# Operands of VectorE's chunk products copied into PSUM by ScalarE in four groups of chunks

### What does this kernel compute?

```python
def step(S, inp):
    q_t, k_t, v_t, a_t, b_t = inp
    Sk = jnp.einsum('bhij,bhj->bhi', S, k_t)
    a = a_t[..., None, None]
    b = b_t[..., None, None]
    S = a * (S - b * Sk[..., :, None] * k_t[..., None, :]) + b * v_t[..., :, None] * k_t[..., None, :]
    o = jnp.einsum('bhij,bhj->bhi', S, q_t)
    return (S, o)
...
h = h + _L0_attn_ref(_layernorm(h, axis=-1), ...)
h = h + _L0_ffn_ref(_layernorm(h, axis=-1), ...)
```

### What was edited?

ScalarE copies the solved keys and `kend` of four groups of chunks into PSUM banks 1, 2, 5 and 6, two copies for each group. From the second chunk of such a group on (up to four chunks fit), `prod` and `terms` read the copy. TensorE's later use of those banks waits for the `terms` that read them, and its idle matmuls (`warm`) write bank 3 instead of 5. The chunks with copies are 4 and 5, 7 and 8 of tile 0, and 1 and 2, 4, 5 and 6 of tile 1: nine of the 16 that follow the first.

```diff
+CELL_BANK = {(0, 1): 1, (0, 2): 2, (1, 0): 5, (1, 1): 6}
+CELL_GROUPS = tuple(CELL_BANK)
+CELL_MOST = 512 // (2 * C * DH)
+CELLS_AT = {(0, 3): (0, 1), (0, 6): (0, 2), (1, 0): (1, 0), (1, 3): (1, 1)}
...
+def cell_end(i, grp):
+    a, b = GROUPS[i][grp]
+    return min(b, a + CELL_MOST)
...
+        def cell_operands(i, grp):
+
+            a, b = GROUPS[i][grp][0], cell_end(i, grp)
+            at = (b - a) * C * DH
+            keys, ends = (bank[CELL_BANK[i, grp]][:, n * at:(n + 1) * at] for n in range(2))
+            return (keys.rearrange("p (n c j) -> p n c j", c=C, j=DH), ends.rearrange("p (n j c) -> p n j c", j=DH, c=C))
...
             def first_up(u):
                 if u < UP_BANKS:
 
+                    pe.wait_ge(dve_terms, CHUNKS[0])
                     pe.wait_ge((act_qsq, act_ksq, act_v)[u], TILES)
...
                     pe.wait_ge(dve_PQ, TILES * C)
+                    pe.wait_ge(dve_terms, CHUNKS[0] + cell_end(1, 1))
...
-                    pe.matmul(bank[5][:, 0:P], mean_w[:], mean_w[:], start=True, stop=True)
+                    pe.matmul(bank[3][:, 0:P], mean_w[:], mean_w[:], start=True, stop=True)
...
+            def cells(i, grp):
+
+                a, b = GROUPS[i][grp][0], cell_end(i, grp)
+                keys, ends = cell_operands(i, grp)
+                if (i, grp) in DVE_SOLVES:
+                    act.wait_ge(dve_X, (DVE_SOLVES.index((i, grp)) + 1) * (C - 1))
+                else:
+                    act.wait_ge(pool_X, (POOL_SOLVES.index((i, grp)) + 1) * (C - 1))
+                act.wait_ge(pool_kend, group_no(i, grp) + 1)
+                act.wait_ge(dve_PQ, (i + 1) * C)
+                act.activation(keys, X[i][:, a:b, :, ROWS:], ACT.Copy).then_inc(act_cells, 1)
+                act.activation(ends, kend[i][:, a:b], ACT.Copy).then_inc(act_cells, 1)
...
                     decay(0, c)
+                if (0, c) in CELLS_AT:
+                    cells(*CELLS_AT[0, c])
...
                 decay(1, c)
+                if (1, c) in CELLS_AT:
+                    cells(*CELLS_AT[1, c])
...
+                keys, ends = X[i][:, c, :, ROWS:], kend[i][:, c]
+                if (i, grp) in CELL_BANK and not first and c < cell_end(i, grp):
+                    n = c - GROUPS[i][grp][0]
+                    keys, ends = (ap[:, n] for ap in cell_operands(i, grp))
+                    if n == 1:
+                        dve.wait_ge(act_cells, 2 * CELL_GROUPS.index((i, grp)) + 2)
...
                     dve.tensor_tensor(prod[:, :, :, 0:DH], S[:, g].unsqueeze(2).to_broadcast(shape),
-                                      X[i][:, c, :, ROWS:].unsqueeze(1).to_broadcast(shape), ALU.mult)\
+                                      keys.unsqueeze(1).to_broadcast(shape), ALU.mult)\
...
                 dve.tensor_tensor(terms[:, :, :, 0:C], W[i][:, c].unsqueeze(2).to_broadcast(shape),
-                                  kend[i][:, c].unsqueeze(1).to_broadcast(shape), ALU.mult)\
+                                  ends.unsqueeze(1).to_broadcast(shape), ALU.mult)\
```

More of the change, by code:

```diff
@@ L296, in fused_block @@
                              "pe_last_down", "pe_h1"))
-        (act_sq, act_rstd, act_k, act_q, act_v, act_ksq, act_qsq, act_lane_rstd, act_guard, act_tanh, act_gate, act_neg,
+        (act_sq, act_rstd, act_k, act_q, act_v, act_ksq, act_qsq, act_lane_rstd, act_guard, act_cells, act_tanh, act_gate, act_neg,
          act_decay, act_sums, act_turned, act_t9, act_hs, act_h1) = (
             sem(n) for n in ("act_sq", "act_rstd", "act_k", "act_q", "act_v", "act_ksq", "act_qsq", "act_lane_rstd",
-                             "act_guard", "act_tanh", "act_gate", "act_neg", "act_decay", "act_sums", "act_turned", "act_t9",
+                             "act_guard", "act_cells", "act_tanh", "act_gate", "act_neg", "act_decay", "act_sums", "act_turned", "act_t9",
                              "act_hs", "act_h1"))
```

### What does the profiler show before the change?

The page is one execution under the profiler, slowest core; times in us unless marked ns, Lnnn a source line. Parts: engine busy times, 40 slices in busy tenths (PEclk is TensorE's granted clock), DMA queues, the critical chain, the costliest instruction groups (busy, mean ns, idle before and its releaser), DMA issues.

```text
span 132.1 us, 2544 instructions; the slowest of 8 cores (130.4 to 132.1 us)
## 1 busy us (share of the span) xinstructions
PE 91.6 (69%) x924; PEld 84.7 (64%) x924; DVE 96.7 (73%) x223; ACT 28.2 (21%) x84; POOL 68.9 (52%) x125
## 2 busy tenths in 40 slices
PE   6956969231200006994998879779969799999991
PEld 6945959230100006993997758678959699899970
DVE  0003473599999999999999997999999952374252
ACT  3001353041010221122121132454300011161200
POOL 3000232599849998979977997433299700100000
PEclk9999999955555555899999999999999999999999
DMA  3993245775369899100000000000500000000001
GB/s 85 240 276 111 51 74 117 166 195 125 144 181 310 285 355 357 45 0 2 0 0 5 0 0 2 0 5 2 201 0 0 5 0 17 27 5 0 0 0 40
DMA packets 10679, 11.32 MB, mean 86 GB/s; under 512 B 6956, under 2 KB 9132, under 8 KB 10412
## 3 DMA queue, kind: packets, MB, share of 16 engines
q1 hardware_dynamic: 9548, 9.79, 26.4%
q10 hardware_dynamic: 1120, 1.39, 3.5%
HBM read 9.91 MB, written 1.27 MB: 85 GB/s over the span
## 4 chain that ended last, share of the span: by engine, by line
POOL 31%; PE 23%; DVE 17%; issue 13%; DMA 10%; ACT 1%; SPq 1%; POOLq 0%; DVEq 0%
PE bank L445 17%; POOL read L1047 11%; DMA patch_room<-w_patch 6%; POOL read L1055 5%; PE bank L639 4%; POOL pool_room L344 3%; DMA wq_room<-comb_d 3%; POOL X L351 3%; DVE prod L1267 2%; DVE S L1289 2%; POOL heads_room L1064 2%; DMA comb_d<-comb 2%; DVE W L1273 2%; POOL qdec L1018 1%; POOL rstd L944 1%
## 5 line engine op out<-in xcount | busy, mean ns | idle before, releaser
L1047 POOL TENSOR_TENSOR read<-S,qdec 128x256 f32<-128x256 f32 x32 | 23.1, 734 | 10.0 <-DVE terms L1282 7.1
L445 PE MATMUL bank<-read,cst 128*128 128x128 f32 (+1 forms) x120 | 15.6, 294 | 18.4 <-POOL read L1055 18.4
L445 PEld LDWEIGHTS bank<-read,cst 128*128 128x128 f32 x120 | 15.2, 210 | 18.8 <-issue 16.7
L687 PE MATMUL bank<-mean_w 128*128 128x128 f32 x100 | 14.3, 304 | 1.1 <-DVE mean_w L1112 1.1
L687 PEld LDWEIGHTS bank<-mean_w 128*128 128x128 f32 x100 | 13.5, 217 | 1.2 <-DVE mean_w L1112 1.1
L944 POOL TENSOR_TENSOR rstd<-vare,minus_half 72x2 f32<-72x2 f32 (+1 forms) x4 | 3.0, 743 | 21.6 <-DVE vare L1139 21.5
L1267 DVE TENSOR_TENSOR prod<-S,X 128x512 f32<-128x512 f32 x16 | 13.8, 860 | 0.3
L1289 DVE TENSOR_REDUCE S<-terms 128x128 f32<-128x640 f32 x16 | 13.0, 812 | 0.2
L1282 DVE TENSOR_TENSOR terms<-W,kend 128x512 f32<-128x512 f32 x16 | 12.5, 783 | 0.1
L445 PE MATMUL bank<-x,wu 128*128 128x144 f32 (+1 forms) x80 | 10.7, 285 | 1.9 <-ACT heads_room L873 1.6
L837 ACT ACTIVATE terms<-S,gam 128x128 f32<-128x128 f32 x15 | 7.9, 526 | 19.1 <-DVE S L1289 19.1
(11 more groups left out here) (126 smaller groups left out, 167.1 us busy)
## 6 DMA issues: line engine op xcount, KB each, us to landing
wu<-w_up SPq DMA_DIRECT2D x1, 2048.0 KB, 11.6
wd<-w_down SPq DMA_DIRECT2D x1, 2048.0 KB, 18.4
wq_room<-comb_d SPq DMA_DIRECT2D x1, 648.0 KB, 4.3
patch_room<-w_patch ACTq DMA_DIRECT2D x2, 256.0 KB, 4.7
wsu<-w_shared_up SPq DMA_DIRECT2D x1, 512.0 KB, 12.3
patch_room<-patches SPq DMA_DIRECT2D x3, 144.0 KB, 5.5
kin<-k_d SPq DMA_DIRECT2D x1, 384.0 KB, 4.6
qin<-q_d SPq DMA_DIRECT2D x1, 384.0 KB, 3.4
```

Of the source, the lines that this page charges most:

```text
L445: mm = pe.matmul(dst, l, r, start=(n == 0), stop=(n == len(pairs) - 1))
L687: pe.matmul(bank[5][:, 0:P], mean_w[:], mean_w[:], start=True, stop=True)
L1047: pool.tensor_tensor(read[:, c, dims], S[:, g, :, dims].rearrange("p r j -> p j r").unsqueeze(3) .to_broadcast([P, half, ROWS, C]), qdec[i ...
```

### What were the times without the change?

| | |
|---|---|
| median of 3 runs (134.15 to 135.82) | 135.53 us |
| the profiled execution | 134.29 us |
| its span on the slowest core | 132.1 us (cores 130.4 to 132.1) |
| VectorE busy | 96.7 us (73%), 223 instructions |
| GpSimd busy | 68.9 us (52%), 125 |
| ScalarE busy | 28.2 us (21%), 84 |
| TensorE busy | 91.6 us (69%), 924 |
| VectorE busy from 55 to 68 us | 12.69 of 13.00 us |
| GpSimd busy from 55 to 68 us | 11.33 of 13.00 us |
| `prod` L1267, 16 times | 13.8 us, mean 860 ns |
| `terms` L1282, 16 times | 12.5 us, mean 783 ns |
| sum to W L1273, 16 times | 11.4 us, mean 712 ns |
| sum to S L1289, 16 times | 13.0 us, mean 812 ns |
| chain that ended last, by engine | POOL 31%, PE 23%, DVE 17%, issue 13%, DMA 10% |
| routing weights stored and loaded back, in that chain | 89.40 to 95.87 us |
| last matmuls and outputs, in that chain | from 103.29 us |

### What was expected?

One chain through VectorE, the chunk loop of product, sum, product, sum, was taken to bound the kernel until about 103 us. 1.1 + 0.4 - 0.3 = 1.2 us less gave 134.2 us, range 132.6 to 135.8.

### Faster or slower?

Change in run time: -1.5%.

| | before | after |
|---|---|---|
| median, 10 runs each (lowest to highest) | 135.62 us (133.99 to 138.91) | 133.05 us (132.28 to 136.71) |
| ratio after / before, 95% interval | | 0.9845 [0.9794, 0.9897] |
| span of the slowest core, profiled execution | 132.1 us | 130.9 us |
| VectorE busy | 96.7 us | 95.0 us |
| GpSimd busy | 68.9 us | 64.4 us |

The kernel became 1.55% faster, about 2.1 us. The measurement puts it between 1.0% and 2.1%.

A forecast was written before the change was run, and what follows sets the result against it.

The forecast's parts named there:

- The mechanism: Chunk loop: VectorE products with both operands in SBUF and GpSimd instructions take turns; one operand in PSUM ends that.
- VectorE's own stalls: Chunk loop products: 0.38 + 0.31 + 0.16 us in three rows, about 0.05 in each of five others; some 1.1 us less.
- The root before the second norm: GpSimd's reciprocal root, 1.14 us under a product, mean 0.74; about 0.4 of VectorE's 0.78 us idle goes.
- The cost of a PSUM operand: Products reading PSUM: each may cost some 15 ns more, 0.3 us over 18 products.
- ScalarE's copies: Eight copies on ScalarE, some 0.4 us each as an estimate, fit in its idle time.
- The way to a slower kernel: Released GpSimd runs into VectorE's other SBUF products, solves above all, with PSUM cost on top: 136.2 us; slower 0.04.
- the gain goes through to the end: After the routing weights: their transfer, GpSimd's weighting and the last matmuls shift with the 1.2 us gained before.

### Why was the prediction right, and where it was off?

**The mechanism held.** Said was that VectorE's products with both operands in SBUF and GpSimd's instructions take turns, and that an operand in PSUM ends this. The products of the fifth, sixth and twelfth chunk fell from 1.07, 1.00 and 0.85 us to 0.67, 0.67 and 0.68, and GpSimd's same 125 instructions from 68.9 us busy to 64.4. That this is the main cause of the faster kernel is shown by the change with its copies written into SBUF instead of PSUM: same copies, same order, same waits, and the kernel took 134.62 us beside 134.97 for the one before, ratio 0.998 [0.994, 1.002], with the fifth chunk's product back at 1.06 us. The Trainium skill, "SBUF — State Buffer", section "Who interferes with whom", says that a VectorE instruction with two SBUF inputs contends with a GpSimd instruction that reads SBUF, and that one with at most one SBUF input, outside the 2-port perf modes, doesn't; the pair of runs agrees.

**The size of VectorE's own stalls held in the sum, less so in its parts.** Said were 1.1 us less in VectorE's own products. By the second product of the twelfth chunk, before the root below had any effect, 1.16 us had gone. Of this 0.85 went in the fifth and sixth chunk, where 0.69 was said: short instructions right behind the two products also became shorter (0.61 to 0.55 and 0.29 to 0.22 us). The twelfth chunk brought about 0.08 instead of 0.16, since its sum didn't start as much earlier as the product had become shorter. That these two misses nearly cancel is luck. With only the fifth and sixth chunk reading their copies the routing weights came 0.85 of the 1.47 us earlier. So more than half of the gain is two long collisions, and not the nine chunks evenly.

**The root before the second norm held in its term, with a detour.** Said were 0.4 us less of VectorE's idle time before the second norm, because GpSimd's reciprocal square root would no longer be held up by a product. The root went from 1.14 to 0.70 us, the idle time from 0.78 to 0.34. But the product behind it (two SBUF operands, untouched by the change) then took 1.47 us instead of 0.80, and the next one 0.68 instead of 1.21. From the start of the first to the end of the second, 1.93 us became 2.07. So 0.31 us were left of the term. With only the second product of each chunk reading PSUM the root changes in the same way: the routing weights came 0.42 us earlier, 0.31 of it here.

**The cost of a PSUM operand was the step that missed.** Said were some 15 ns for each of 18 products, 0.3 us, taken from one product of 288 elements from PSUM in 0.45 us and one of 512 from SBUF in 0.69. Those two differ in length, so they alone don't give a price. It isn't there: with no GpSimd instruction beside it a product of 512 elements took 0.69 us from SBUF and 0.69 us from PSUM, and 0.67 to 0.69 from PSUM with GpSimd at work. Without this term the sum would have been 1.5 us; 1.47 were measured up to the routing weights (1.16 of the stalls and 0.31 of the root). ScalarE's copies, said to be 0.4 us each and to fit in its idle time, took 0.30 to 0.48, and with them in SBUF the kernel lost nothing. In the Trainium skill, "VectorE: DVE Perf Modes", the table of cycles adjusted for errata has 58 cycles of fixed cost for SBUF sources and 120 for PSUM ones; by it, if one operand in PSUM counts as a PSUM source, 18 products would cost 1.2 us more (an estimate from that page: 62 cycles at 0.96 GHz each). The trace doesn't agree with the table: the two products show no difference at its resolution of 0.01 us.

**The way to a slower kernel exists, and was weak.** Said was that a released GpSimd runs into other SBUF products. With PSUM only for the product with the keys, that happened at the other product of the same chunks: 12.91 us for its sixteen against 12.53 before. Its ratio was 0.9957 [0.9911, 1.0002], not clear of no change. Changing both products closes that way for the chunks with copies, which is why the whole (1.47 us up to the routing weights) is worth more than its halves (0.70 and 0.42).

**Predicted 134.2 us, measured 133.05.** That the gain goes through to the end held: 1.47 us at the routing weights, 1.92 at the last output in the one pair of traces. In that pair the further 0.45 us lie nearly all in the store and reload of the routing weights (7.01 us before, 6.56 after). That stretch differs by more than 1 us between cores of one and the same kernel, and over eight traces it took 6.80 us on average with, and 6.84 without, PSUM operands in the second products of the late chunks. So it is put down to chance, which is argued and not shown. Yet not all beyond 1.47 us is chance: over all executions compared, the eight cores gained 1.7 us on average, 0.24 more than by the routing weights. In the same eight traces the work from GpSimd's start on the loaded weights to the last output took 33.55 us with such operands and 33.79 without. GpSimd and VectorE work side by side there too; that they collide less is a guess, and no run tests it. When the whole change was timed again the ratio was 0.9881 [0.9791, 0.9972]. 1.47 us is 1.1% and 1.7 us 1.3%; the first interval, 1.0 to 2.1%, holds both.

### What carries over to other kernels?

Where VectorE and GpSimd both have little idle time, compare the same instruction at different places. Here one took 0.69 us in one place and 1.07 in another: it was blocked by the other engine and not slow, and one operand in PSUM, copied there by a ScalarE with idle time, took the block away. Count the gain from the places where the instruction is long, not from the number of instructions, and change neighbouring products together, because the released engine otherwise arrives early at the next one. Busy time of a blocked engine counts its waiting, so a chain that names it may name the victim.

### What did the runs show that was not expected?

VectorE can be passed over more than once. At 78.67 us after the change its product of 288 elements started, some 0.45 us of work by the same size read from PSUM. GpSimd's instructions at 78.73 (0.40 us) and 79.10 (0.73 us) both ran at their usual speed first, and the product ended at 80.14, after 1.47 us. Before the change that product started at 80.38 and took 0.80 us. What came after it on VectorE, and GpSimd beside it, in the two timelines of before:

```profile
81.10 1.21 DVE L1267 TENSOR_TENSOR prod<-S,X 128x512 f32<-128x512 f32 x1
```

```profile
80.44 0.40 POOL L1055 TENSOR_TENSOR read<-W,PQ 128x128 f32<-128x128 f32 x1
80.80 0.96 POOL L1018 TENSOR_TENSOR qdec<-qin,first_q 128x320 f32<-128x320 f32 x1
```

There the same product got in between the same two GpSimd instructions (the second took 0.96 us instead of 0.73). It isn't the moment of the start against GpSimd's that made this difference: in both kernels GpSimd's small read starts 0.06 us after the product, and the second instruction 0.42 after it. Yet all eight cores of the kernel before show 0.80 us and all eight after show 1.47. The same holds in the other kernels: 1.46 or 1.47 us on every core where the root took 0.70 us, 0.46 to 0.80 where it took 1.14. What decides it stays open. It moved 0.67 us from one instruction to its neighbour with little change in their sum.
